# Self-attention kernel: p transposed in 32x32 blocks by VectorE and exchanged by DMA, in place of TensorE transposes

## Chip, core and metric

The kernel runs on one core of a Trainium2 chip. The metric is the device time of one execution in microseconds (us), the median of the runs shown; smaller is better.

## What is computed

x has shape (1024, 64, 128): `setup_inputs` draws 2048 batches of 64 rows of 128 numbers, float32. The four weights are 128x128.

```python
q = jnp.einsum('bmd,de->bme', x, Wq)
k = jnp.einsum('bmd,de->bme', x, Wk)
v = jnp.einsum('bmd,de->bme', x, Wv)
r = jnp.einsum('bmd,de->bme', x, Wr)
scores = jnp.einsum('bme,bne->bmn', q, k)
alphas = jax.nn.softmax(scores, axis=2)
new_e = jnp.einsum('bmn,bne->bme', alphas, v)
return jax.nn.relu(r + new_e)
```

(The first of these shapes is that of the reference's own constants; the array that is drawn has 2048 batches, and the kernel goes through all of them.)

## The kernel before

The 2048 batches are cut into 128 "pairs". A pair is two chunks (c = 0, 1) of 512 rows, each four tiles t of 128 rows, and a tile holds two batches of 64 rows. So one pair is 16 batches, 512 KB of x and 512 KB of output. Every engine runs its own program over the pairs, `step(n, k, r)`: the first eight steps are written out, then a loop goes over rounds of four pairs (r is the buffer, k the round), then the last steps are written out. The steps of different engines meet in semaphores alone, and each engine takes its work strictly in the order of its program.

For pair n the work is this.

- SyncE (its DMA queue, "SPq") loads x in 32x32 blocks into `x_in`, four DMAs of 128 KB per pair (`load`, L162), when the transposes of the pair that used the buffer are done (`reload`), and stores 512 KB of output (L177). Loads and stores share this one queue.
- VectorE (DVE) transposes the blocks (`transpose_x`, L412), which gives x transposed, `xt`. ScalarE (ACT) rounds it to fp32r (`xt_hi`, L338), and GpSimd (POOL) takes the rest (`xt_lo`, L493).
- TensorE (PE) forms t = G x with G from Wq and Wk (`project_t`, L219 to L221) and x[Wr Wv] (`product`, L232 to L237), in fp32r with high and low parts. ACT copies both out of PSUM (L344, L350).
- PE forms the scores in fp32 in 64x64 quadrants (`score`, L257), in two halves: in the first, row group a of the array works on chunk a, in the second on the other chunk. Between the two halves stands `attend` of pair n-3 in the order of pairs (L274: p times v, 64x64 quadrants, 128 columns); the second half waits for `s_begun` (the first has ended) and `att_begun` (chunk 0 of attend has).
- DVE takes the row maximum and subtracts it (L416, L423), ACT the exponential (L357), DVE the sum and its reciprocal (L428, L434), POOL multiplies (`normalise`, L502: `p_norm`). POOL also copies halves of v to the other partitions (`swap_v`, L523: `v_swapped`), since in a quadrant p and v must lie on the same partitions.
- p must be transposed for attend. PE does it by four matmuls with the identity (`transpose_p`, L285) into PSUM, and DVE copies the result to SBUF (`copy_pt`, L440: `p_t`).
- DVE adds x Wr (`add_residual`, L447), ACT takes the relu (`rectify`, L363).

PE's step n is: project_t(n+1) chunk 0, product(n) chunk 0, project_t(n+1) chunk 1, product(n) chunk 1, first half of score(n+1), attend(n-2), second half of score(n+1), transpose_p(n-1). Just ahead of the last matmul of product(n) it waits for all that the block behind it needs (`await_block`): `t_copied`, `shift_ready` of the pair before, `pt_copied`, `v_moved`, `y_added`. DVE's step n starts at `s_ready` (scores of pair n done): maximum, shift, add_residual(n-3) chunk 0, copy_pt(n-2), add_residual(n-3) chunk 1, sums, inverses, transpose_x(n+3) for both chunks. POOL's step n is swap_v(n-1), normalise(n), rest_of_x(n+3).

PSUM is full: `t_ps` and `prod` take two banks each, `parts` the four others, and each of its four banks holds a half of scores or transposed p beside a half of attend's results.

Of the kernel before, what the change touches and what calls it, by code (L numbers as in the profile page):

```python
# [6 lines left out]
def recommender_self_attention(  # L7
# [7 lines left out]
):  # L15

# [28 lines left out]
    x_blocks = x.flatten_outer_dims().rearrange("(c n i) (q j) -> c q i n j", n=C * T * Q, i=S, q=Q)  # L45
    out_chunks = out.flatten_outer_dims().rearrange("(c t p) d -> c p t d", p=P, t=C * T)

    with ExitStack() as ctx:
# [30 lines left out]
        p_t = sb("p_t", [P, 2, C, 2, P])  # L79
# [5 lines left out]


        parts = ps("parts", [P, 4, 2, 2 * D])
        s_ps = [parts[:, c, 0].rearrange("p (t m) -> p t m", t=T) for c in range(C)]
        pt_ps = [parts[:, 2 + c, 0].rearrange("p (h m) -> p h m", h=2) for c in range(C)]
        att_ps = [[parts[:, 2 * c + e, 1] for e in range(2)] for c in range(C)]  # L90
# [14 lines left out]
        x_loaded = [sem(f"x_loaded_{s}") for s in range(R)]  # L105
# [20 lines left out]
        pt_ready = sem("pt_ready")  # L126
        pt_copied = sem("pt_copied")
        att_begun = sem("att_begun")
        att_ready = sem("att_ready")
# [25 lines left out]
        @block.sync  # L155
        def _(sp):
            sp.dma_start(w_in[:, 0, :], Wq).then_inc(qk_loaded, 16)

            def load(n, r):

                for q in range(Q):
                    sp.dma_start(x_in[q * S:(q + 1) * S, r].rearrange("i c (n j) -> i (c n) j", j=S),  # L162
                                 x_blocks[n, q]).then_inc(x_loaded[r], 16)

            def load_quad(c, qs, loaded):

                for q in qs:
                    sp.dma_start(x_in[q * S:(q + 1) * S, 0, c].rearrange("i (n j) -> i n j", j=S),
                                 x_blocks[0, q][:, c * T * Q:(c + 1) * T * Q]).then_inc(loaded, 16)

            def reload(n, r):
                sp.wait_ge(xt_ready, (n - R) * C + C)
                load(n, r)
# [12 lines left out]
            load_quad(0, range(2), x_first)  # L186
            load_quad(1, range(Q), x_loaded[0])
            for n in range(1, R):
                load(n, n)
            run(sp, step, -3, PAIRS + 3)  # L190
            for s in range(R):
                sp.wait_ge(y_stored[s], 16 * len(range(s, PAIRS, R)))

        @block.tensor
        def _(pe):
            def keep_warm(n):

                for _ in range(n):
                    pe.matmul(att_ps[0][0][:, 0:P], warm[:], warm[:], start=True, stop=True)  # L199
# [5 lines left out]
            for n in range(2):  # L205
                last = pe.transpose(parts[:, 2, 0, n * D:(n + 1) * D], w_in[:, n, :], ident[:])
# [38 lines left out]
            def score(n, r, second, attended):  # L245

                if second:

                    pe.wait_ge(s_begun, n * 4 + 4)
                    if attended:  # L250
                        pe.wait_ge(att_begun, n * 4 - 8)
                    pe.sem_inc(s_resumed, 1)
                for t in range(T):
                    for a, b in QUARTERS:
                        c = a ^ second
                        d, rows = slice(a * M, (a + 1) * M), slice(t * P + b * M, t * P + (b + 1) * M)
                        last = pe.matmul(s_ps[c][b * M:(b + 1) * M, t], xt[d, r, c, rows], t_sb[d, r % 2, c, rows],  # L257
                                         start=not second and t == 0, stop=bool(second), skip_group_check=True)
# [9 lines left out]
            def attend(r, scored):  # L268
                for c in range(C):
                    for h in range(2):  # L270
                        for e, b in QUARTERS:
                            half = slice(e * M, (e + 1) * M)
                            v = ev[half, r, c, 1, e, h] if e == b else v_swapped[half, r, c, h]
                            last = pe.matmul(att_ps[c][e][b * M:(b + 1) * M, h * D:(h + 1) * D],  # L274
                                             p_t[half, r % 2, c, h, b * M:(b + 1) * M], v,
                                             start=c == 1 or not scored, stop=True, skip_group_check=True)
                            if h == 1:
                                last.then_inc(att_ready if c == 1 else att_begun, 1)

            def transpose_p(n, r):  # L280

                pe.wait_ge(p_ready, n + 1)
                for c in range(C):
                    for h in range(2):
                        last = pe.transpose(pt_ps[c][:, h], p_norm[:, r % 2, c, 2 * h:2 * h + 2].rearrange("p a b -> p (a b)"),  # L285
                                            ident[:])
                last.then_inc(pt_ready, 1)

            def step(n, k, r):
                scored, attended, transposed = exists(n + 1), past(n, 2) and exists(n - 2), past(n, 1) and exists(n - 1)  # L290
# [19 lines left out]
                if scored:  # L310
                    score(n + 1, (r + 1) % R, 0, attended)
                if attended:
                    attend((r - 2) % R, scored)
                if scored:
                    score(n + 1, (r + 1) % R, 1, attended)
                if transposed:
                    transpose_p(n - 1, (r - 1) % R)
# [4 lines left out]
        def _(act):  # L322
# [9 lines left out]
            act.copy(w_t[:].rearrange("p a b -> p (a b)"), parts[:, 2, 0]).then_inc(w_t_copied, 1)  # L332
# [26 lines left out]
            def rectify(n, k, r, c):  # L359
                act.wait_ge(y_added, n * C + c + 1)  # L360
                if c == 0 and past(n, R):
                    act.wait_ge(y_stored[r], k * 16)
                act.activation(y_out[:, r, c].rearrange("p h e d -> p e h d"),  # L363
                               y_pre[:, r % 2, c].rearrange("p e (h d) -> p e h d", h=2), ACT.Relu).then_inc(y_ready, 1)
# [38 lines left out]
        def _(dve):  # L403
            def transpose_x(n, k, r, c):
                if not past(n, 1) and c == 0:
                    dve.wait_ge(x_first, 64)
                elif c == 0 or not past(n, 1):
                    dve.wait_ge(x_loaded[r], k * 64 + 64)
# [5 lines left out]
            def maximum(n, r):  # L414
                dve.wait_ge(s_ready, n * 4 + 4)
                dve.tensor_reduce(row_max[:, r % 2], parts[:, 0:C, 0].rearrange("p c (t m) -> p c t m", t=T),  # L416
                                  AX.X, ALU.max).then_inc(max_ready, 1)

            def shift(n, r):
# [3 lines left out]
                dve.tensor_tensor(shifted[:, r % 2], parts[:, 0:C, 0].rearrange("p c (t m) -> p c t m", t=T),  # L423
# [12 lines left out]
            def copy_pt(n, r):  # L436
                dve.wait_ge(pt_ready, n + 1)
                if past(n, 2):
                    dve.wait_ge(att_ready, n * 4 - 4)
                dve.tensor_copy(p_t[:, r % 2].rearrange("p c h m -> p c (h m)"), parts[:, 2:4, 0]).then_inc(pt_copied, 1)  # L440

            def add_residual(n, r, c):

                dve.wait_ge(att_ready if c else att_begun, n * 4 + 4)
                if past(n, 2):
                    dve.wait_ge(y_ready, (n - 2) * C + c + 1)
                dve.tensor_tensor(y_pre[:, r % 2, c], parts[:, 2 * c:2 * c + 2, 1],  # L447
                                  ev[:, r, c, 0].rearrange("p e h d -> p e (h d)"), ALU.add).then_inc(y_added, 1)
# [11 lines left out]
            def step(n, k, r):  # L460
# [23 lines left out]
        def _(pool):  # L484
# [10 lines left out]
            def normalise(n, r):  # L495
                pool.wait_ge(inv_ready, n + 1)
                if past(n, 1):
                    pool.wait_ge(v_moved, n * 4)
                if past(n, 2):
                    pool.wait_ge(pt_ready, n - 1)  # L500
# [9 lines left out]
            def swap_v(n, r):  # L510


                if exists(n + 3):
# [3 lines left out]
                for c in range(C):  # L517
                    pool.wait_ge(prod_copied, (n * C + c) * 2 + 2)
                    for e in range(2):
                        if past(n, 1) or c or e:  # L520
                            pool.wait_ge(v_moved, n * 4 + c * 2 + e)
                        pool.sem_inc(v_awaited, 1)
                        pool.tensor_copy(v_swapped[e * M:(e + 1) * M, r, c], ev[(1 - e) * M:(2 - e) * M, r, c, 1, e])\  # L523
                            .then_inc(v_moved, 1)
# [38 lines left out]
```

## Time and profile before

| what | us |
|---|---|
| median of 3 runs | 901.07 |
| lowest and highest of them | 900.79, 901.29 |
| the profiled execution, its own time | 901.68 |
| span of its profile, first to last instruction | 899.9 |
| PE busy in the span | 886.2 (98%) |
| ACT, POOL, DVE busy | 732.4, 678.7, 675.4 |
| granted TensorE clock, mean | 0.998 of full |

The span leaves out 1.8 us of the profiled execution's own time. An engine's busy time is the union of its instructions' times; a TensorE matmul is shown with its pipeline's length, so that consecutive ones overlap, and what one costs is read from the starts of consecutive rows. A fp32 matmul of 64x64 or 128x128 stands in the trace as two records ("x32" are 16 matmuls in the code), one of fp32r or a transpose as one.

### The profile page before, as it was taken

How to read it: one execution, taken by the hardware profiler on the slowest of the kernel's cores; microseconds unless marked ns; L12 is line 12 of the kernel's file. 1: busy time of each engine (PE TensorE's matmuls, PEld its weight loads, DVE VectorE, ACT ScalarE, POOL GpSimd, SP SyncE). 2: the span in 40 equal slices, each digit the busy share in tenths (PEclk: the TensorE clock that was granted, in tenths of full speed). 3: DMA queues.
4: the chain of work that ended last, by engine and by line, in shares of the span. 5: the costliest groups of instructions: out<-in, count | busy, mean ns of one | idle time of the engine just before them, and what ended most of it. 6: DMA issues, size and time to landing. Idle time of an engine off the chain costs nothing.

```text
span 899.9 us, 45682 instructions
## 1 busy us (share of the span) xinstructions
PE 886.2 (98%) x16664; PEld 820.2 (91%) x16664; DVE 675.4 (75%) x1155; ACT 732.4 (81%) x1413; POOL 678.7 (75%) x1030
## 2 busy tenths in 40 slices
PE   8999999999999999999999999999999999999995
PEld 7999999999999999999999999999999999999994
DVE  5677777777777777777777777777777777777774
ACT  6888888887888888788878888887888888788874
POOL 4887777777777777777777777777777777777772
PEclk9999999999999999999999999999999999999999
DMA  9877777767776776777677677767776776777533
GB/s 157 142 156 167 148 147 153 166 140 155 158 153 143 156 167 140 151 155 160 142 155 163 147 147 155 164 140 153 157 156 145 157 163 141 150 158 157 120 94 120
DMA packets 666271, 134.95 MB, mean 150 GB/s; under 512 B 534656, under 2 KB 666240, under 8 KB 666240
## 3 DMA queue, kind: packets, MB, share of 16 engines
q1 hardware_dynamic: 664752, 134.19, 71.3%
q10 hardware_dynamic: 1488, 0.33, 0.2%
q8 instruction: 21, 0.34, 0.2%
q14 instruction: 10, 0.08, 0.0%
HBM read 67.37 MB, written 67.11 MB: 149 GB/s over the span
## 4 chain that ended last, share of the span: by engine, by line
PE 98%; ACT 1%; DVE 0%; POOL 0%; ACTq 0%; issue 0%; DVEq 0%
PE parts L257 16%; PE prod L232 14%; PE prod L237 13%; PE prod L233 13%; PE parts L274 12%; PE parts L285 8%; PE t_ps L219 7%; PE t_ps L221 7%; PE t_ps L220 7%; DVE y_pre L447 0%; POOL xt_lo L493 0%; ACT y_out L363 0%; PE parts L199 0%; ACT L330 0%; ACTq L325 0%
## 5 line engine op out<-in xcount | busy, mean ns | idle before, releaser
L493 POOL TENSOR_TENSOR xt_lo<-xt,xt_hi 128x512 fp32r<-128x512 f32 x255 | 323.8, 1292 | 92.7 <-ACT xt_hi L338 92.7
L232 PE MATMUL prod<-w_hi,xt_hi 128*128 128x256 f32 x1024 | 289.3, 283 | 0.7 <-ACT ev L350 0.7
L233 PE MATMUL prod<-w_lo,xt_hi 128*128 128x256 f32 x1024 | 288.5, 282 | 0.0
L237 PE MATMUL prod<-w_hi,xt_lo 128*128 128x256 f32 x1024 | 288.5, 282 | 0.0
L523 POOL COPY v_swapped<-ev 64x256 f32<-64x256 f32 x512 | 202.8, 396 | 100.1 <-POOL v_swapped L523 63.1
L350 ACT COPY ev<-prod 128x512 f32<-128x512 f32 x512 | 273.0, 588 | 0.9
L344 ACT COPY t_sb<-t_ps 128x512 f32<-128x512 f32 x256 | 150.3, 587 | 150.5 <-PE t_ps L221 149.7
L416 DVE TENSOR_REDUCE row_max<-parts 128x8 f32<-128x512 f32 x128 | 88.6, 692 | 188.0 <-PE parts L257 188.0
L232 PEld LDWEIGHTS prod<-w_hi,xt_hi 128*128 128x128 f32 x1024 | 194.0, 189 | 14.6 <-ACT ev L350 0.9
L233 PEld LDWEIGHTS prod<-w_lo,xt_hi 128*128 128x128 f32 x1024 | 194.3, 190 | 9.4
L237 PEld LDWEIGHTS prod<-w_hi,xt_lo 128*128 128x128 f32 x1024 | 194.5, 190 | 0.0
L257 PE MATMUL parts<-t_sb,xt 64*64 64x64 f32 x8192 | 177.3, 223 | 1.4 <-PE parts L257 0.8
L412 DVE STREAM_TRANSPOSE xt<-x_in 128x512 f32<-128x512 f32 x256 | 167.0, 690 | 14.6 <-DMA x_in<-in_r_x_dram 6.1
L447 DVE TENSOR_TENSOR y_pre<-parts,ev 128x512 f32<-128x512 f32 x256 | 174.3, 681 | 2.9 <-PE parts L274 2.9
L363 ACT ACTIVATE y_out<-y_pre 128x512 f32<-128x512 f32 x256 | 164.6, 643 | 4.1 <-DVE y_pre L447 4.1
L257 PEld LDWEIGHTS parts<-t_sb,xt 64*64 64x64 f32 x8192 | 146.5, 134 | 22.9 <-ACT t_sb L344 1.1
L502 POOL TENSOR_TENSOR p_norm<-probs,row_inv 128x256 f32<-128x256 f32 x256 | 151.5, 612 | 17.1 <-DVE row_inv L434 6.2
L338 ACT CAST xt_hi<-xt 128x512 fp32r<-128x512 f32 x256 | 146.9, 633 | 1.6 <-DVE xt L412 1.6
L274 PE MATMUL parts<-ev,p_t 64*64 64x128 f32 x2048 | 133.6, 269 | 2.9 <-DVE y_pre L447 2.9
L274 PE MATMUL parts<-v_swapped,p_t 64*64 64x128 f32 x2048 | 133.6, 270 | 0.0
L274 PEld LDWEIGHTS parts<-ev,p_t 64*64 64x64 f32 x2048 | 109.4, 133 | 3.5 <-DVE p_t L440 3.4
L219 PE MATMUL t_ps<-xt_hi,g_hi 128*128 128x512 f32 x256 | 111.9, 437 | 0.5 <-POOL xt_lo L493 0.5
(34 smaller groups left out, 982.1 us busy)
## 6 DMA issues: line engine op xcount, KB each, us to landing
out_dram<-y_out SPq DMA_DIRECT2D x128, 512.0 KB, 3.5
x_in<-in_r_x_dram SPq DMA_DIRECT2D x508, 128.0 KB, 2.7
x_in<-in_r_x_dram SPq DMA_DIRECT2D x6, 64.0 KB, 2.7
x_in<-in_r_x_dram ACTq DMA_DIRECT2D x2, 64.0 KB, 2.6
w_in<-in_L_rec_Wk_dram ACTq DMA_DIRECT2D x1, 64.0 KB, 2.0
w_in<-in_L_rec_Wq_dram SPq DMA_DIRECT2D x1, 64.0 KB, 2.3
w_in<-in_L_rec_Wr_dram ACTq DMA_DIRECT2D x1, 64.0 KB, 2.8
w_in<-in_L_rec_Wv_dram ACTq DMA_DIRECT2D x1, 64.0 KB, 3.0
```

The lines of the kernel that those rows point to most:

```text
L219: pe.matmul(t_ps[:, c], g_hi[:], xh, start=True, stop=False)
L232: pe.matmul(prod[:, h, e], xh, w_hi[:], start=True, stop=False)
L233: pe.matmul(prod[:, h, e], xh, w_lo[:], start=False, stop=False)
L237: last = pe.matmul(prod[:, h, e], xl, w_hi[:], start=False, stop=True)
L257: last = pe.matmul(s_ps[c][b * M:(b + 1) * M, t], xt[d, r, c, rows], t_sb[d, r % 2, c, rows], start=not second and t == 0, stop=bool(secon ...
L274: last = pe.matmul(att_ps[c][e][b * M:(b + 1) * M, h * D:(h + 1) * D], p_t[half, r % 2, c, h, b * M:(b + 1) * M], v, start=c == 1 or not s ...
L350: act.copy(ev[:, r, c, :, :, h].rearrange("p v e d -> p e v d"), prod[:, h].rearrange("p e (v d) -> p e v d", v=2)).then_inc(prod_copied, 1)
L363: act.activation(y_out[:, r, c].rearrange("p h e d -> p e h d"), y_pre[:, r % 2, c].rearrange("p e (h d) -> p e h d", h=2), ACT.Relu).then ...
L412: dve.transpose(xt[:, r, c], x_in[:, r, c]).then_inc(xt_ready, 1)
L447: dve.tensor_tensor(y_pre[:, r % 2, c], parts[:, 2 * c:2 * c + 2, 1], ev[:, r, c, 0].rearrange("p e h d -> p e (h d)"), ALU.add).then_inc( ...
L493: pool.tensor_tensor(xt_lo[:, r, c], xt[:, r, c], xt_hi[:, r, c], ALU.subtract).then_inc(xt_lo_ready, 1)
L523: pool.tensor_copy(v_swapped[e * M:(e + 1) * M, r, c], ev[(1 - e) * M:(2 - e) * M, r, c, 1, e])\
```

## The change

PE no longer transposes p. DVE transposes `p_norm` in 32x32 blocks twice, once into `p_t` and once into `p_off`. In each 64x64 square the two blocks on the diagonal are then right in `p_t`; the two others must change places, across partitions, and SyncE does this with four DMAs per pair (`swap_p`: 32 partitions x 8 tiles x 32 numbers, 32 KB each, from `p_off` into `p_t`). Attend waits for `p_moved`. Because a tile's p is now transposed within its own 64 partitions, in odd tiles (t = 1, 3) the scores are computed on exchanged halves of the partitions, so that every tile's v and p meet with only half of v swapped: `swap_v` has two copies of 64x512 in place of four of 64x256. PSUM no longer holds transposed p: scores have two banks of their own (`s_ps`), and attend's results two (`att_ps`), and attend is cut in two halves like score, the second waiting for `att_begun`. x is loaded for two pairs at a time, four DMAs of 256 KB every second step. The core of the diff:

```diff
-            def load(n, r):
+            def load(m, s):
 
                 for q in range(Q):
-                    sp.dma_start(x_in[q * S:(q + 1) * S, r].rearrange("i c (n j) -> i (c n) j", j=S),
-                                 x_blocks[n, q]).then_inc(x_loaded[r], 16)
+                    sp.dma_start(x_in[q * S:(q + 1) * S, 2 * s:2 * s + 2].rearrange("i r c (n j) -> i (r c n) j", j=S),
+                                 x_blocks[m, q]).then_inc(x_loaded[s], 16)
...
+            def swap_p(n, r):
+
+                sp.wait_ge(p_turned, n * 2 + 2)
+                for b in range(2):
+                    for j in range(2):
+                        of, to = b * M + (1 - j) * S, b * M + j * S
+                        sp.dma_start(p_t[to:to + S, r % 2, :, :, (1 - j) * S:(2 - j) * S].rearrange("p c t i -> p (c t) i"),
+                                     p_off[of:of + S, r % 2, :, :, j * S:(j + 1) * S].rearrange("p c t i -> p (c t) i"))\
+                          .then_inc(p_moved[r], 16)
...
             def step(n, k, r):
-                if exists(n + 3) and exists(n + 3 + R):
-                    reload(n + 3 + R, (r + 3) % R)
+                if past(n, 1) and exists(n - 1):
+                    swap_p(n - 1, (r - 1) % R)
+                if r % 2 == 0 and exists(n + 3) and exists(n + 3 + R):
+
+                    m, km, rm = at(n, k, r, 6)
+                    reload(n + 3, km * (R // 2) + rm // 2, rm // 2)
                 if exists(n - 3):
                     store(n - 3, (r - 3) % R)
...
                 for t in range(T):
-                    for a, b in QUARTERS:
-                        c = a ^ second
+                    for a, o in QUARTERS:
+                        c, b = a ^ second, o ^ t % 2
...
             def await_attend(n, k, r):
-                pe.wait_ge(pt_copied, n + 1)
-                pe.wait_ge(v_moved, n * 4 + 4)
+                pe.wait_ge(p_moved[r], k * 64 + 64)
+                pe.wait_ge(v_moved, n * 2 + 2)
                 if past(n, 1):
                     pe.wait_ge(y_added, n * C)
 
-            def attend(r, scored):
+            def attend(n, r, second):
+
+                if second:
+                    pe.wait_ge(att_begun, n * 4 + 4)
+                    pe.sem_inc(att_resumed, 1)
                 for c in range(C):
-                    for h in range(2):
-                        for e, b in QUARTERS:
-                            half = slice(e * M, (e + 1) * M)
-                            v = ev[half, r, c, 1, e, h] if e == b else v_swapped[half, r, c, h]
...
+                    for e in range(2):
+                        for o in range(2):
+                            h, b, half = o ^ second, o ^ e, slice(o * M, (o + 1) * M)
+                            v = v_swapped[half, r, c, h] if e else ev[half, r, c, 1, 0, h]
+                            last = pe.matmul(att_ps[b * M:(b + 1) * M, h, c, e * D:(e + 1) * D],
+                                             p_t[half, r % 2, c, 2 * h + e], v, start=True, stop=True)
...
-            def copy_pt(n, r):
-                dve.wait_ge(pt_ready, n + 1)
-                if past(n, 2):
+            def transpose_p(n, k, r):
+
+                dve.wait_ge(p_ready, n + 1)
+                if past(n, 2):
+                    dve.wait_ge(p_moved[(r - 2) % R], (k if r >= 2 else k - 1) * 64 + 64)
                     dve.wait_ge(att_ready, n * 4 - 4)
-                dve.tensor_copy(p_t[:, r % 2].rearrange("p c h m -> p c (h m)"), parts[:, 2:4, 0]).then_inc(pt_copied, 1)
+                for turned in (p_off, p_t):
+                    dve.transpose(turned[:, r % 2].rearrange("p c t m -> p (c t m)"),
+                                  p_norm[:, r % 2].rearrange("p c t m -> p (c t m)")).then_inc(p_turned, 1)
...
                 if exists(n - 3):
                     add_residual(n - 3, (r - 3) % R, 0)
-                if exists(n - 2):
-                    copy_pt(n - 2, (r - 2) % R)
-                if exists(n - 3):
                     add_residual(n - 3, (r - 3) % R, 1)
+                if past(n, 1) and exists(n - 1):
+                    transpose_p(*at(n, k, r, -1))
```

How this moves instructions shows best at three places. PE, from the end of product(n) to the next project_t, before (parts holds scores, attend's results and transposed p; a count is one of matmuls in the code):

```order
L237 MATMUL prod<-w_hi,xt_lo 128x256 [waits v_moved,pt_copied,y_added,shift_ready,t_copied]
L257 MATMUL parts<-t_sb,xt 64x64 x16
L274 MATMUL parts<-ev,p_t 64x128 x2
L274 MATMUL parts<-v_swapped,p_t 64x128 x2
...
L257 MATMUL parts<-t_sb,xt 64x64 [waits s_begun,att_begun]
L257 MATMUL parts<-t_sb,xt 64x64 x15
L285 MATMUL parts<-ident,p_norm 128x128 [waits p_ready]
L285 MATMUL parts<-ident,p_norm 128x128 x3
L219 MATMUL t_ps<-xt_hi,g_hi 128x512 [waits t_copied,xt_lo_ready]
```

The same place of PE's program in the changed kernel (s_ps are scores, att_ps attend's results):

```order
L253 MATMUL prod<-w_hi,xt_lo 128x256 [waits v_moved,p_moved_1,y_added,shift_ready,t_copied]
L271 MATMUL s_ps<-t_sb,xt 64x64 x16
L292 MATMUL att_ps<-ev,p_t 64x128 x2
L292 MATMUL att_ps<-v_swapped,p_t 64x128 x2
L292 MATMUL att_ps<-ev,p_t 64x128 x2
L292 MATMUL att_ps<-v_swapped,p_t 64x128 x2
L271 MATMUL s_ps<-t_sb,xt 64x64 [waits s_begun]
L271 MATMUL s_ps<-t_sb,xt 64x64 x15
L292 MATMUL att_ps<-ev,p_t 64x128 [waits att_begun]
L292 MATMUL att_ps<-ev,p_t 64x128
L292 MATMUL att_ps<-v_swapped,p_t 64x128 x2
```

The four transposes are gone, eight of the sixteen matmuls of attend have moved behind the second half of the scores, and they have a wait of their own; the wait ahead of the block is for the DMAs (`p_moved`) and no longer for DVE's copy.

DVE, one step, before:

```order
L416 TENSOR_REDUCE row_max<-parts 128x8
L423 TENSOR_TENSOR shifted<-parts,row_max 128x512
L447 TENSOR_TENSOR y_pre<-parts,ev 128x512
L440 COPY p_t<-parts 128x512
L447 TENSOR_TENSOR y_pre<-parts,ev 128x512
L428 TENSOR_REDUCE row_sum<-probs 128x8
L434 RECIPROCAL row_inv<-row_sum 128x8
L412 STREAM_TRANSPOSE xt<-x_in 128x512 x2
```

DVE, one step, in the changed kernel:

```order
L421 TENSOR_REDUCE row_max<-s_ps 128x8
L428 TENSOR_TENSOR shifted<-s_ps,row_max 128x512
L455 TENSOR_TENSOR y_pre<-att_ps,ev 128x512 x2
L448 STREAM_TRANSPOSE p_off<-p_norm 128x512
L448 STREAM_TRANSPOSE p_t<-p_norm 128x512
L433 TENSOR_REDUCE row_sum<-probs 128x8
L439 RECIPROCAL row_inv<-row_sum 128x8
L417 STREAM_TRANSPOSE xt<-x_in 128x512 x2
```

One copy from PSUM has gone and two transposes from SBUF to SBUF have come, ahead of the sums and of the transposes of x.

SyncE's queue in the loop of the changed kernel, a step that loads and the next, which doesn't (ISA rows are register work):

```order
L183 DMA p_t<-p_off 32x8x32 x4
L174 ISA
L163 ISA
L163 DMA x_in<-in_r_x_dram 32x64x32
L163 ISA
L163 DMA x_in<-in_r_x_dram 32x64x32
L163 ISA
L163 DMA x_in<-in_r_x_dram 32x64x32
L163 ISA
L163 DMA x_in<-in_r_x_dram 32x64x32
...
L189 DMA out_dram<-y_out 128x8x128
L179 ISA
L183 DMA p_t<-p_off 32x8x32 x4
```

Before, each step had four loads of half that size and a store, and no `p_t` in the queue; now a swap stands behind eight loads' worth of x and a store of 512 KB.

## Rows read from the trace of the kernel before

**Rows 1.** The page: busy time by engine, and the chain that ended last by engine.

```profile
PE 886.2 (98%) x16664; PEld 820.2 (91%) x16664; DVE 675.4 (75%) x1155; ACT 732.4 (81%) x1413; POOL 678.7 (75%) x1030
PE 98%; ACT 1%; DVE 0%; POOL 0%; ACTq 0%; issue 0%; DVEq 0%
```

**Rows 2.** Windows: length, busy time of each engine (count), clock, DMA share, GB/s.

```profile
400.00:428.00 28.00, 28.00 (x562) 26.01 (x557) 21.64 (x37) 23.30 (x46) 21.79 (x34) 1.00 0.71 150
```

**Rows 3.** Timeline of PE, 402 to 409: start, length, instruction, count.

```profile
402.12 0.47 PE L219 MATMUL t_ps<-xt_hi,g_hi 128*128 128x512 f32 x1
...
406.34 0.28 PE L237 MATMUL prod<-w_hi,xt_lo 128*128 128x256 f32 x1
406.55 0.69 PE L257 MATMUL parts<-t_sb,xt 64*64 64x64 f32 x32
407.07 0.28 PE L274 MATMUL parts<-ev,p_t 64*64 64x128 f32 x2
...
407.94 0.69 PE L257 MATMUL parts<-t_sb,xt 64*64 64x64 f32 x32
408.57 0.66 PE L285 MATMUL parts<-ident,p_norm 128*128 128x128 f32 x4
408.98 0.47 PE L219 MATMUL t_ps<-xt_hi,g_hi 128*128 128x512 f32 x1
```

**Rows 4.** Timeline of PE, an early step without attend and without transposes.

```profile
17.01 0.69 PE L257 MATMUL parts<-t_sb,xt 64*64 64x64 f32 x32
17.96 0.69 PE L257 MATMUL parts<-t_sb,xt 64*64 64x64 f32 x32 [0.26 <-PE parts L257]
18.58 0.50 PE L219 MATMUL t_ps<-xt_hi,g_hi 128*128 128x512 f32 x1
```

**Rows 5.** Timeline of PE, tail: end of attend(125), transposes, start of attend(127).

```profile
886.95 0.28 PE L274 MATMUL parts<-ev,p_t 64*64 64x128 f32 x2
...
887.17 0.66 PE L285 MATMUL parts<-ident,p_norm 128*128 128x128 f32 x4
...
892.46 0.33 PE L274 MATMUL parts<-ev,p_t 64*64 64x128 f32 x2 [1.48 <-DVE y_pre L447]
```

**Rows 6.** Timeline of DVE, one step.

```profile
401.89 0.69 DVE L416 TENSOR_REDUCE row_max<-parts 128x8 f32<-128x512 f32 x1 [1.31 <-PE parts L257]
...
403.83 0.68 DVE L440 COPY p_t<-parts 128x512 f32<-128x512 f32 x1
404.43 0.68 DVE L447 TENSOR_TENSOR y_pre<-parts,ev 128x512 f32<-128x512 f32 x1
...
406.03 1.30 DVE L412 STREAM_TRANSPOSE xt<-x_in 128x512 f32<-128x512 f32 x2
```

**Rows 7.** Who waited for whom, 400 to 456: us in total, times, longest.

```profile
DVE row_max L416 <- PE parts L257: 11.4, 8, 1.5
ACT t_sb L344 <- PE t_ps L221: 9.4, 8, 1.2
POOL xt_lo L493 <- ACT xt_hi L338: 5.4, 8, 0.7
```

**Rows 8.** Timeline of SyncE's queue, the loads of one step.

```profile
400.78 2.41 SPq L162 DMA_DIRECT2D x_in<-in_r_x_dram  x4
```

**Rows 9.** Windows: loads alone (10 to 15), stores alone (880 to 885).

```profile
10.00:15.00 5.00, 3.57 (x73) 2.37 (x73) 2.45 (x5) 2.88 (x7) 2.51 (x2) 1.00 1.11 176
880.00:885.00 5.00, 4.27 (x114) 4.00 (x105) 3.06 (x5) 2.66 (x6) 1.98 (x5) 1.00 0.36 106
```

**Rows 10.** Line L162, the 508 loads of 128 KB: issue to landing.

```profile
DMA to landing us min/median/max: 2.1/2.7/4.2
```

**Rows 11.** Groups by line: the copies of v on POOL.

```profile
L523 POOL COPY v_swapped<-ev 64x256 f32<-64x256 f32 x512 | 202.8, 396 | 100.1 <-POOL v_swapped L523 63.1
```

**Rows 12.** Timeline of ACT, the rounding of x in the same step.

```profile
400.86 1.15 ACT L338 CAST xt_hi<-xt 128x512 fp32r<-128x512 f32 x2
```

More of the change, by code:

```diff
@@ L78, in recommender_self_attention @@
         p_norm = sb("p_norm", [P, 2, C, T, M])
-        p_t = sb("p_t", [P, 2, C, 2, P])
+        p_off = sb("p_off", [P, 2, C, T, M])
+        p_t = sb("p_t", [P, 2, C, T, M])
         y_pre = sb("y_pre", [P, 2, C, 2, 2 * D])
@@ L84, in recommender_self_attention @@
         prod = ps("prod", [P, 2, 2, 2 * D])
[L87 to L90, printed above, removed]
+        s_ps = ps("s_ps", [P, C, 2 * T, M])
+        att_ps = ps("att_ps", [P, 2, C, 2 * D])
         qk_loaded = sem("qk_loaded")
@@ L104, in recommender_self_attention @@
         x_first = sem("x_first")
-        x_loaded = [sem(f"x_loaded_{s}") for s in range(R)]
+        x_second = sem("x_second")
+        x_loaded = [sem(f"x_loaded_{s}") for s in range(R // 2)]
+        p_moved = [sem(f"p_moved_{s}") for s in range(R)]
         v_awaited = sem("v_awaited")
@@ L180, in step @@
             def step(n, k, r):
-                if exists(n + 3) and exists(n + 3 + R):
-                    reload(n + 3 + R, (r + 3) % R)
+                if past(n, 1) and exists(n - 1):
[3 more added lines that the diff above has]
+                    reload(n + 3, km * (R // 2) + rm // 2, rm // 2)
                 if exists(n - 3):
                     store(n - 3, (r - 3) % R)
[L186 to L189, printed above, removed]
+            load_first(0, 1, range(2), x_first)
+            load_first(1, 1, range(Q), x_second)
+            load_first(2, 2, range(Q), x_loaded[0])
+            load(1, 1)
             run(sp, step, -3, PAIRS + 3)
@@ L198, in keep_warm @@
                 for _ in range(n):
-                    pe.matmul(att_ps[0][0][:, 0:P], warm[:], warm[:], start=True, stop=True)
+                    pe.matmul(att_ps[:, 0, 0, 0:P], warm[:], warm[:], start=True, stop=True)
             pe.wait_ge(warm_ready, 1)
@@ L205, in _ @@
             for n in range(2):
-                last = pe.transpose(parts[:, 2, 0, n * D:(n + 1) * D], w_in[:, n, :], ident[:])
+                last = pe.transpose(t_ps[:, 1, n * D:(n + 1) * D], w_in[:, n, :], ident[:])
             last.then_inc(w_t_ready, 1)
@@ L280, in transpose_p @@
[L280 to L287, printed above, removed]
+                    for e in range(2):
[4 more added lines that the diff above has]
+                                             p_t[half, r % 2, c, 2 * h + e], v, start=True, stop=True)
+                            if c == 1:
+                                last.then_inc(att_ready if second else att_begun, 1)
@@ L289, in step @@
             def step(n, k, r):
-                scored, attended, transposed = exists(n + 1), past(n, 2) and exists(n - 2), past(n, 1) and exists(n - 1)
+                scored, attended = exists(n + 1), past(n, 2) and exists(n - 2)
                 def await_block():
@@ L309, in step @@
                     await_block()
[L310 to L317, printed above, removed]
+                for second in range(2):
+                    if scored:
+                        score(n + 1, (r + 1) % R, second)
+                    if attended:
+                        attend(n - 2, (r - 2) % R, second)
             run(pe, step, -1, PAIRS + 2)
@@ L404, in transpose_x @@
             def transpose_x(n, k, r, c):
[L405 to L408, printed above, removed]
+                if not past(n, 1):
+                    dve.wait_ge(x_second if c else x_first, 64)
+                elif c == 0:
+                    dve.wait_ge(x_loaded[r // 2], k * 64 + 64)
                 if past(n, R):
@@ L516, in swap_v @@
                     pool.wait_ge(p_ready, n + 1)
[L517 to L524, printed above, removed]
+                for o in range(2):
+                    if o:
+                        pool.wait_ge(v_moved, n * 2 + 1)
+                    pool.sem_inc(v_awaited, 1)
+                    pool.tensor_copy(v_swapped[o * M:(o + 1) * M, r], ev[(1 - o) * M:(2 - o) * M, r, :, 1, 1])\
+                        .then_inc(v_moved, 1)
             def step(n, k, r):
```

51 lines of the change are left out of this document (23 added, 28 removed).

## Prediction

> **What bounds the kernel now.** I read the page's busy times and its chain first: PE is busy for 98% of the span, and 98% of the chain that ended last is PE's own work [rows 1]. Then the windows of the middle: PE has no idle time at all there, the clock is full, and the other three engines are busy for 77 to 83% [rows 2]. So a pair costs what PE's program costs. Two starts of the same instruction give it: 402.12 and 408.98, that is 6.86 us a pair [rows 3]. The waits of the same stretch say how far the others are behind: over its eight pairs DVE idles 11.4 us for the scores (1.43 a pair), ACT 9.4 (1.18), POOL 5.4 (0.68) [rows 7]. These are the margins into which the change moves work, and the DMA share of 0.71 [rows 2] is the fourth.
>
> **PE: what goes.** The block from the first half of the scores to the next project_t takes 408.98 - 406.55 = 2.43 us: first half 0.52, attend 0.87, second half 0.63, transposes 0.41 [rows 3]. The 0.63 is 0.52 and 0.11 for going from 64x64 quadrants to the full array; at the end of attend the same step can be seen apart: within it one row of a kind follows the other by 0.11 (0.87 over eight), and the next kind comes 0.22 behind the last [rows 5]. In the changed kernel the matmuls of scores and attend are as many and of the same size, on the same quadrants: 0.52 + 0.44 + 0.52 + 0.44 + 0.11 = 2.03. Straight behind quadrants the first projection takes 0.50, behind transposes 0.47 [rows 4, 3]: 0.03 more, 2.06. Saving: 0.37 us a pair, so 6.49.
>
> The bounds are those of the waits inside. A wait for the first half of the scores with nothing in between costs 17.96 - 17.01 - 0.52 = 0.43 us [rows 4]. Half of attend, 0.44, now lies in between, which just covers it; chunk 1 of attend, as long, covered the same kind of wait (`att_begun`) before, and no idle time stands ahead of the second half [rows 3]. The new wait for `att_begun` has 0.52 of scores over it. I take nothing for both; if each let 0.05 through, the saving would be 0.27, and if there is some gain, since the banks of scores and attend are apart now, it ends at the 0.41 of the transposes themselves.
>
> **DVE: what comes.** A step takes from 401.89 to 407.33, 5.44 us [rows 6]. The copy of p (0.60 from its start to the next) goes. Two transposes come, and the pair of them for x takes 1.30 of which the second starts 0.6 after the first; in a row of others each is worth 0.6 to 0.65. I take 1.22: 5.44 - 0.60 + 1.22 = 6.06, against 6.49. Margin 0.43. Its bounds are 1.2 and, if nothing overlapped and each waited 0.15 for its semaphores, 1.7: 6.54, which would be DVE as the bound at about today's gain.
>
> ACT has 5.68 of work and margin 0.8. It rounds x at 400.86, 5.6 us into a PE step that began at 395.26, one period before 402.12 [rows 12, 3]; the first transposed x will be there 6.06 - 0.61 = 5.4 after DVE's start, which is some 0.3 ahead of PE's, so nothing moves. POOL has 6.18 [rows 7] and loses two of its four copies with their gaps; a copy of twice the width lies between 396 and 792 ns [rows 11], and even at the latter two fewer gaps of 0.16 leave it under 5.9. I count both at nothing: their cover is PE's step of 6.49.
>
> **The queue: what comes.** Loads alone moved 176 GB/s with the DMA engines full [rows 9]; a pair's 0.524 MB is then 3.0 us of DMA time. Stores alone, 106 GB/s at a share of 0.36, are 0.524 MB / 106 x 0.36 = 1.8 us. Together 4.8, and 0.71 x 6.86 = 4.9 says the same. The swap moves 4 x 32 KB in pieces of 128 bytes like the loads: a quarter of a load's pieces, 0.75 us if a piece between two places of SBUF costs what one from HBM does. No row shows such a transfer. Below, it could cost half of that; above, I go to four times, 3.0. The sum at 0.75 is 5.6 of 6.49, 87%.
>
> Can it be late? The worst is the swap behind the loads. Count from DVE's step n (even), 0. x of pair n+3 is transposed at 6.1, then SyncE issues four double loads: 6.0 us of DMA, to 12.1. The store behind them is 1.8: 13.9. p(n) is turned at 6.49 + 3.84 = 10.3, and the swap is done behind the store at 14.7. A load lands at the least 2.1 after its issue [rows 10], of which 0.75 is its own; so 1.35 more: 16.0. SyncE's own time fits under it (0.6 for an issue with its register work [rows 8]). Attend(n) is two PE steps on: PE's step starts 0.3 after DVE's, and the wait stands 406.34 - 402.12 = 4.2 into it [rows 3]: 2 x 6.49 + 0.3 + 4.2 = 17.5. Margin 1.5 us. So the swap is hidden; its cover is those two steps.
>
> One rule of the skill speaks against this. The Trainium skill, "DMA: Bandwidth & Descriptors", Rules for kernel authors, has small transfers under 64 KB as mostly overhead, about 2 us fixed each. Taken by turns, four of 32 KB would be 8 us a pair by that page (an estimate), and 126 x (8 - 6.86) = 144 us slower. The trace has no turns: four loads are issued in 2.41 us [rows 8] and each lands in 2.7 [rows 10]; one after another they would need 10.8 of a step of 6.86. So I leave it only the small chance of the last rival.
>
> **Ends.** At the start x of pair 2 must wait for pair 3 in the same load: 2.1 MB at 176 GB/s from 2 us on is 14, landed by 15.3, and DVE wants it at 14.7; at most 0.6. At the tail 5.5 us lie between the end of attend(125) and attend(127) [rows 5]; now it is 0.3 to the adds, 1.2 for them, 1.3 for two transposes, some 1.2 for the issues and 2.1 to land, 6.1: 0.6 more, and 0.2 I add for the adds that also have to be done. Together 1.4.
>
> **Sum.** 126 x 0.37 = 46.6, less 1.4, is 45.2. The profiled execution took 901.68, so 856.5; the median of the runs is 0.6 below it: 855.9. Predicted 856.
>
> **The rivals.**
> - (B) Part of it comes back, 0.17. DVE at 6.54 or a little over, PE waiting for a first half of scores or of attend (0.05 to 0.25 a pair), or a swap that lands 2 us late: since the wait is two steps on, each us beyond the margin costs 0.5 a pair. 866 to 897, say 872. For it: the DVE margin is 0.43, the cover of `s_begun` 0.44 for 0.43. Against: the equal cover before.
> - (C) Slower, 0.08: the DMA engines become the bound. Decides where the swap's DMA time passes 6.86 - 4.87 = 2.0 us a pair, 2.7 times a load's pieces. At three times, 4.87 + 2.25 = 7.12, 126 x 0.26 = 33: 934. For it: loads alone do fill the engines [rows 9], and swaps share their queue. Against: 87% by the equal price.
> - (D) No change, 0.02: B and C meet at 901 by accident.
> - (E) The forecast, 0.73: 850 to 866, 856.
>
> Faster 0.73 + 0.17 = 0.90, within 0.2% (about what a measurement of this kernel can tell from no change) 0.02, slower 0.08. The range: 850 at the low end, the forecast's own; above, it takes in the nearer two thirds of B: 850 to 885. The forecast's own is 850 to 866.
>
> **What would show it.** L235 to L235 on PE 6.49 apart; no row of idle PE time; the block 2.06. DVE waiting for scores about 0.4 a pair, and a row of two transposes of p at 1.3. The swaps landing about 2.5 us after issue at odd steps and 4 or more behind loads; DMA share 0.87. Wrong if PE waits for `p_t<-p_off`, if the swap's landing exceeds 5 us, or if DVE has no idle time left.

## The result and the profile after

The changed kernel takes 913.91 us (median of 4, 911.37 to 914.85) against 901.18 us for the one before: ratio 1.0137, 95% interval 1.0116 to 1.0158. It is slower; 856 was forecast, with a range up to 885.

The page of the changed kernel: busy time by engine, and the chain that ended last, by engine (SPq is SyncE's queue) and by line. They answer to [rows 1].

```profile
PE 860.2 (94%) x16152; PEld 767.7 (84%) x16152; DVE 749.7 (82%) x1283; ACT 738.3 (81%) x1413; POOL 632.8 (69%) x774
SPq 80%; issue 9%; PE 9%; DMA 1%; DVE 0%; ACT 0%; DVEq 0%; ACTq 0%
SPq L183 37%; SPq L163 29%; SPq L189 12%; PE att_ps L292 2%; PE s_ps L271 2%; PE prod L253 1%; PE prod L248 1%; PE prod L249 1%; PE t_ps L235 1%; DMA p_t<-p_off 1%; SPq L169 1%; PE t_ps L236 1%; PE t_ps L237 1%; SPq L149 0%; SPq L179 0%
```

PE does 26 us less than before, and is no longer the bound. 80% of the chain is SyncE's queue: not the transfers (DMA has 1%), but the instructions that start them. 37% are the exchanges (L183), 29% the loads (L163), 12% the stores (L189).

The windows of the changed kernel, as in [rows 2]:

```profile
400.00:428.00 28.00, 26.95 (x535) 24.11 (x530) 23.80 (x41) 23.38 (x46) 20.19 (x25) 1.00 0.87 173
```

PE idles 1.05 us in 28, at full clock, and the DMA share is 0.87, the number that was forecast. The timeline of PE around three starts of a step:

```profile
401.32 0.49 PE L235 MATMUL t_ps<-xt_hi,g_hi 128*128 128x512 f32 x1
...
406.32 0.36 PE L253 MATMUL prod<-w_hi,xt_lo 128*128 128x256 f32 x1 [0.61 <-DMA p_t<-p_off]
406.61 0.69 PE L271 MATMUL s_ps<-t_sb,xt 64*64 64x64 f32 x32
...
407.56 0.69 PE L271 MATMUL s_ps<-t_sb,xt 64*64 64x64 f32 x32
408.07 0.33 PE L292 MATMUL att_ps<-ev,p_t 64*64 64x128 f32 x2
...
408.67 0.50 PE L235 MATMUL t_ps<-xt_hi,g_hi 128*128 128x512 f32 x1
...
415.18 0.50 PE L235 MATMUL t_ps<-xt_hi,g_hi 128*128 128x512 f32 x1
```

Against [rows 3]: a step without a wait takes 415.18 - 408.67 = 6.51 us (6.86 before), and the block from the scores to the next projection 408.67 - 406.61 = 2.06, to the hundredth the sum of the forecast. The other step takes 7.35: PE stands ahead of the last matmul of product for the exchange. The mean of the two is 6.93, more than 6.86.

SyncE's queue over the same two pairs, against [rows 8]:

```profile
400.16 1.42 SPq L189 DMA_DIRECT2D out_dram<-y_out  x1
401.72 3.02 SPq L183 DMA_DIRECT2D p_t<-p_off  x4
404.93 0.45 SPq L189 DMA_DIRECT2D out_dram<-y_out  x1
405.89 2.76 SPq L183 DMA_DIRECT2D p_t<-p_off  x4
409.03 4.55 SPq L163 DMA_DIRECT2D x_in<-in_r_x_dram  x4
413.86 1.42 SPq L189 DMA_DIRECT2D out_dram<-y_out  x1
```

From store to store 13.70 us pass, and 12.20 of them are the first five of these groups; the rest are register work and short waits. The queue is never free for long. By line, the least, the median and the longest time of one such instruction in ns, for exchanges, loads and stores (the durations are of the queue's instruction, not of the transfer); behind the exchanges stands their time from issue to landing:

```profile
L183 SPq DMA_DIRECT2D p_t<-p_off x512: 585/617/1725, 25.9 to 902.8; - x171
DMA to landing us min/median/max: 1.9/2.0/3.6
L163 SPq DMA_DIRECT2D x_in<-in_r_x_dram x252: 349/1152/2679, 7.4 to 853.4; - x126
L189 SPq DMA_DIRECT2D out_dram<-y_out x128: 372/601/2603, 40.9 to 909.4; - x128
```

An exchange lands soon, 2.0 us after its issue in the median. But it takes 0.6 us to issue. What made this so, and why a load takes 1.15, is what the runs had to tell.

### The profile page after: what moved, and what is told of

The parts are those of the page before. It is cut to its first block, busy times and chain, and to the rows that moved or that the text cites. A ratio compares the mean times of both kernels' runs of the same rounds, so it can differ in the third digit from the quotient of the medians.

```text
span 913.1 us, 43947 instructions
## 1 busy us (share of the span) xinstructions
PE 860.2 (94%) x16152; PEld 767.7 (84%) x16152; DVE 749.7 (82%) x1283; ACT 738.3 (81%) x1413; POOL 632.8 (69%) x774
## 4 chain that ended last, share of the span: by engine, by line
SPq 80%; issue 9%; PE 9%; DMA 1%; DVE 0%; ACT 0%; DVEq 0%; ACTq 0%
SPq L183 37%; SPq L163 29%; SPq L189 12%; PE att_ps L292 2%; PE s_ps L271 2%; PE prod L253 1%; PE prod L248 1%; PE prod L249 1%; PE t_ps L235 1%; DMA p_t<-p_off 1%; SPq L169 1%; PE t_ps L236 1%; PE t_ps L237 1%; SPq L149 0%; SPq L179 0%
## 5 line engine op out<-in xcount | busy, mean ns | idle before, releaser
L253 PE MATMUL prod<-w_hi,xt_lo 128*128 128x256 f32 x1024 | 293.5, 287 | 36.1 <-DMA p_t<-p_off 31.2
L355 ACT COPY ev<-prod 128x512 f32<-128x512 f32 x512 | 278.8, 587 | 42.0 <-PE prod L253 41.1
L421 DVE TENSOR_REDUCE row_max<-s_ps 128x8 f32<-128x512 f32 x128 | 88.5, 692 | 127.7 <-PE s_ps L271 127.7
L531 POOL COPY v_swapped<-ev 64x512 f32<-64x512 f32 x256 | 156.0, 609 | 41.6 <-POOL v_swapped L531 21.3
L271 PE MATMUL s_ps<-t_sb,xt 64*64 64x64 f32 x8192 | 178.3, 224 | 1.4 <-PE s_ps L271 0.8
L455 DVE TENSOR_TENSOR y_pre<-att_ps,ev 128x512 f32<-128x512 f32 x256 | 163.7, 681 | 7.5 <-PE att_ps L292 7.5
L292 PE MATMUL att_ps<-ev,p_t 64*64 64x128 f32 x2048 | 162.9, 275 | 6.6 <-DMA p_t<-p_off 5.8
L271 PEld LDWEIGHTS s_ps<-t_sb,xt 64*64 64x64 f32 x8192 | 147.3, 135 | 22.6 <-ACT t_sb L349 1.1
L292 PE MATMUL att_ps<-v_swapped,p_t 64*64 64x128 f32 x2048 | 160.8, 276 | 0.0
L292 PEld LDWEIGHTS att_ps<-ev,p_t 64*64 64x64 f32 x2048 | 111.9, 135 | 8.0 <-DMA p_t<-p_off 6.3
```

The costliest lines, as they stand in the source:

```text
L253: last = pe.matmul(prod[:, h, e], xl, w_hi[:], start=False, stop=True)
L271: last = pe.matmul(s_ps[o * M:(o + 1) * M, c, t], xt[d, r, c, rows], t_sb[d, r % 2, c, rows], start=not second and t == 0, stop=bool(secon ...
L292: last = pe.matmul(att_ps[b * M:(b + 1) * M, h, c, e * D:(e + 1) * D], p_t[half, r % 2, c, 2 * h + e], v, start=True, stop=True)
L355: act.copy(ev[:, r, c, :, :, h].rearrange("p v e d -> p e v d"), prod[:, h].rearrange("p e (v d) -> p e v d", v=2)).then_inc(prod_copied, 1)
L455: dve.tensor_tensor(y_pre[:, r % 2, c].rearrange("p h (e d) -> p h e d", e=2), att_ps[:, :, c].rearrange("p h (e d) -> p h e d", e=2), ev[ ...
```

## Theories

Theory 1: SyncE's program is the bound. It does one thing after another: it issues, and where the queue has no room it stands until the DMA engines have done enough. Theory 2: the DMA engines are the bound, since 1024 pieces of 128 bytes a pair were added to 4096 (the forecast's rival C). Theory 3: PE or DVE were slowed by the change.

## Experiments

Each ratio is to the kernel before, measured beside the run.

**No exchange.** The swap DMAs are left out, and attend waits for DVE:

```diff
-                if past(n, 1) and exists(n - 1):
-                    swap_p(n - 1, (r - 1) % R)
-                pe.wait_ge(p_moved[r], k * 64 + 64)
+                pe.wait_ge(p_turned, n * 2 + 2)
```

> Leaves out the exchange: no swap DMAs are issued, attend waits for DVE's transposes instead, and takes off-diagonal blocks of p that were not exchanged. Theory 1 (SyncE's issue time is the bound: 2.9 us of swaps, 2.3 of loads, 0.9 of stores a pair with its waits make up the 6.93 us of a pair) and theory 2 (the DMA engines are the bound) both expect PE to be the bound again: its step without a wait is 6.51 us, so 913 - 128 x 0.42 and 3 us less at the tail, 855 to 860. If PE's own program or DVE had been slowed by the change (theory 3), it stays above 870.

858.49 us against 900.02, ratio 0.9533 (0.9517 to 0.9549). PE is busy all the time from 400 to 456, and the DMA share is 0.79:

```profile
400.00:456.00 56.00, 56.00 (x1118) 50.73 (x1118) 50.04 (x86) 48.60 (x95) 42.84 (x52) 1.00 0.79 169
```

Theory 3 is out: PE's program with all else that the change brought is worth 41.5 us, near the 45.2 forecast. DVE still waits for the scores at each step, if by less than in [rows 7]:

```profile
DVE row_max L419 <- PE s_ps L269: 4.8, 9, 0.6
```

**Two of four exchanges.** `for j in range(1)` in `swap_p`, and waits for 32.

> Leaves out two of the four exchanges of each pair (p_moved waits for two), so a part of p stays unexchanged. Theory 1: SyncE's two pairs fall from 13.86 by 4 x 0.65 to 11.3 us, below PE's 13.0, so PE is the bound: 857 to 863. Theory 2 (bound by the pieces that the DMA engines move): half of the exchange's pieces are gone, so half of the 56 us come back: 880 to 890.

860.02 us, ratio 0.9552 (0.9536 to 0.9568): nearly all of it comes back, not half, as theory 1 had it. But this run doesn't rule out theory 2, whose 880 to 890 were put too high. By the windows the DMA engines work for 0.79 x 6.51 = 5.1 us a pair without the exchange and for 0.87 x 6.93 = 6.0 with it. Half of the exchange is then about 0.45 us, as much as the 0.42 by which a pair was over PE's 6.51, and a bound by pieces would have given nearly all back too.

**Four small exchanges.** Each moves one tile in eight:

```diff
-                        sp.dma_start(p_t[to:to + S, r % 2, :, :, (1 - j) * S:(2 - j) * S].rearrange("p c t i -> p (c t) i"),
+                        sp.dma_start(p_t[to:to + S, r % 2, 0:1, 0:1, (1 - j) * S:(2 - j) * S].rearrange("p c t i -> p (c t) i"),
```

> Issues all four exchanges, but each moves one tile of eight, 32 x 1 x 32, so the other tiles of p stay unexchanged. Theory 1, with an issue time that belongs to the instruction and not to its pieces: 0.6 us each as before, time 905 to 915. Theory 2: the pieces are nearly gone, time as without exchange, 855 to 865. If the issue time goes with the pieces, the rows show issues of 0.3 to 0.4 and the time is 860 to 875.

877.83 us, ratio 0.9763 (0.9733 to 0.9793): between the two, so both theories missed as they were put. With an eighth of the pieces and as many issues, 19.3 us more than without the exchange stay, of 55.4. The number of issues counts, but not alone. SyncE's queue shows why: four rounds of two pairs, from its store at 410.48 to the one at 462.62, take 13.04 us each, in place of 13.70, and that is just what PE needs (2 x 6.51). A part of the 19.3 is at the start: in the first 100 us PE idles 8.5, and 3.7 without the exchange.

**The price of an issue by itself.** A kernel that only issues DMAs on SyncE, each when the one before has landed, so on an empty queue:

> Computes nothing of the reference: it only issues DMAs on SyncE, eight of each form, each after the one before has landed, to price issue and landing. Theory 1: SBUF to SBUF 32x8x32 takes 0.6 us to issue as in the changed kernel, and 32x1x32 within 0.1 of it; a load of 32x32x32 from HBM 0.3 to 0.45. Theory 2: with nothing else in the queue the exchange issues in 0.3 to 0.4, since the 0.6 came from full queues.

By line: loads from HBM of 32x32x32, 32x64x32 and 32x8x32; then from SBUF to SBUF 32x8x32, 32x1x32 and 32x32x32; then a store of 128x8x128 (least, median, most in ns).

```profile
L59 SPq DMA_DIRECT2D a<-in_r_x_dram x8: 311/312/400, 5.2 to 20.6; - x8
L63 SPq DMA_DIRECT2D a<-in_r_x_dram x8: 311/312/312, 22.8 to 42.9; - x8
L67 SPq DMA_DIRECT2D a<-in_r_x_dram x8: 311/312/312, 45.8 to 57.6; - x8
L71 SPq DMA_DIRECT2D b<-a x8: 585/585/738, 59.4 to 72.8; - x8
L75 SPq DMA_DIRECT2D b<-a x8: 507/507/562, 74.7 to 86.4; - x8
L79 SPq DMA_DIRECT2D b<-a x8: 585/586/633, 88.1 to 104.7; - x8
L87 SPq DMA_DIRECT2D out_dram<-y x8: 372/372/404, 119.3 to 141.8; - x8
```

Two facts. A load's price doesn't go with its pieces: 256, 1024 or 2048 of them, 0.312 each. And a DMA between two places of SBUF costs nearly twice as much to issue, 0.585 with 256 or 1024 pieces. The exchange's 0.6 are thus its own; theory 2's 0.3 to 0.4 missed. In the changed kernel a load's 1.15, and the 1.42 of a store right behind loads, are three to four times their own: the rest is time that SyncE stands, which means that the instruction lasts longer than it does on an empty queue. Issued on an empty queue, two pairs would be 8 x 0.585 + 4 x 0.312 + 2 x 0.372 = 6.7 us, half of the 13.7.

**Single loads.** The changed kernel with the loads of before, `load(n, r)`, four of 128 KB a step.

> The changed kernel with the loads of before: four of 128 KB each step. Computes all. Theory 1 (SyncE's issuing is the bound, swaps at 0.6 us each, plus the time that it stands still on a full queue behind double loads): without the bursts a pair costs SyncE 2.6 + 2.4 + 0.5 + 0.5 = 6.0 to 6.4 us, under PE's 6.51: 860 to 875, faster than both. Theory 2 (the DMA engines' work as a whole, 83% of their time): nothing of it changes, 905 to 920. Theory 1b (only the number of issues counts, 28 per two pairs now against 18 before... that is four more loads for each two pairs at 0.3 each): SyncE grows by 0.6 us a pair, 980 or more.

910.3 us, ratio 1.0104 (1.0088 to 1.0119). I expected 860 to 875 and missed. Its queue, one pair:

```profile
401.37 3.14 SPq L182 DMA_DIRECT2D p_t<-p_off  x4
404.81 2.58 SPq L163 DMA_DIRECT2D x_in<-in_r_x_dram  x4
407.57 0.44 SPq L188 DMA_DIRECT2D out_dram<-y_out  x1
408.43 2.77 SPq L182 DMA_DIRECT2D p_t<-p_off  x4
```

3.14 + 2.58 + 0.44 are 6.16 us, and the register work between makes it 7.06 here; over the 13 pairs from 401.37 to 490.61 it is 6.86 a pair, above PE's 6.51. I had put the exchanges at 2.6 and the gaps at 0.5; in the first three pairs they are 2.8 to 3.1 and 0.7 to 0.9. The chain in this stretch is SyncE's queue again.

**The store on ScalarE.**

```diff
                 if exists(n - 3):
                     rectify(*at(n, k, r, -3), 1)
+                    store(n - 3, (r - 3) % R)
```

> The changed kernel with the output's DMA issued by ScalarE behind its second relu instead of by SyncE. Computes all. Theory 1: SyncE loses 0.45 and 1.42 us of its 13.86 for two pairs, 12.0, under PE's 13.0; ScalarE gains 0.4 a pair on 5.7: PE is the bound, 858 to 866. Theory 2: the DMA engines move as much as before, 905 to 920.

897.76 us, ratio 0.9965 (0.9954 to 0.9976): again far from the expected 858 to 866. Its queue:

```profile
399.54 2.55 SPq L183 DMA_DIRECT2D p_t<-p_off  x4
402.43 6.00 SPq L163 DMA_DIRECT2D x_in<-in_r_x_dram  x4
408.56 7.18 SPq L183 DMA_DIRECT2D p_t<-p_off  x8
416.05 5.78 SPq L163 DMA_DIRECT2D x_in<-in_r_x_dram  x4
```

What SyncE waited for, first in the changed kernel, then in this one (us in total, times, longest):

```profile
SPq L183 <- DVE p_t L448: 16.7, 7, 3.7
```

```profile
SPq L183 <- DVE p_t L447: 43.9, 50, 5.7
```

SyncE is no longer full: it waits 43.9 us for DVE where it waited 16.7. But four double loads at once now hold it for 6.00 us, 1.5 each; that is the pace at which the DMA engines did loads alone (3.0 a pair by [rows 9]). The exchange of one pair stands behind them and goes out with the next pair's, eight in a row, too late for PE.

**Both.** Single loads, and the store on ScalarE.

> Both edits: single loads, and the store issued by ScalarE. Computes all. Theory 1: SyncE has 5.5 us a pair, PE is the bound with more margin: 857 to 862, not more than 1% away from the better of the two alone. Theory 2: 905 to 920.

868.97 us, ratio 0.9647 (0.9634 to 0.9661), faster than both kernels. The two edits are worth 4 and 16 us apart and 45 us together.

**Double loads alone, in the kernel before.**

> One part of the change alone: the kernel before, with x loaded two pairs at a time. Computes all. Theory 1: SyncE has time to spare without swaps (3 us of 6.86 a pair), so nothing changes: 900 to 903. If the double loads by themselves bring x too late or slow other work, it is slower than 905.

900.60 us, ratio 1.0001 (0.9992 to 1.0010): where nothing on the queue is urgent, its standing costs nothing.

**Two double loads in each step.** The four are no longer issued together:

```diff
-                    reload(n + 3, km * (R // 2) + rm // 2, rm // 2)
+                    reload(n + 3, km * (R // 2) + rm // 2, rm // 2, range(2))
+                if r % 2 == 1 and exists(n + 2) and exists(n + 2 + R):
+                    m, km, rm = at(n, k, r, 5)
+                    reload(n + 2, km * (R // 2) + rm // 2, rm // 2, range(2, Q))
```

> The changed kernel with its four double loads issued two in each step instead of four in every second. Computes all. Theory 1 as it stands now (SyncE's program is a serial sum: the time that it stands in loads at the pace of the DMA engines, 3.0 us a pair, then four exchanges of 0.6, then the store): the sum is the same, 895 to 912. If only the burst (8 loads' worth at a time) made the exchange late, it is gone, and the time is 860 to 875.

897.87 us, ratio 0.9964 (0.9951 to 0.9976), as the serial sum had it. In this run the store, behind loads at each step, takes 1.21 to 1.30:

```profile
399.63 2.96 SPq L183 DMA_DIRECT2D p_t<-p_off  x4
402.96 1.63 SPq L163 DMA_DIRECT2D x_in<-in_r_x_dram  x2
404.87 1.21 SPq L189 DMA_DIRECT2D out_dram<-y_out  x1
406.21 3.12 SPq L183 DMA_DIRECT2D p_t<-p_off  x4
```

**The same, with the store on ScalarE.**

> The same with the store issued by ScalarE. Computes all. Serial sum without the store 2.4 + 3.0 to 3.4 and some register work, under 6.5: PE is the bound, 862 to 875, as with single loads and the store on ScalarE. If the earlier gap between the two kernels with the store on ScalarE (898 and 869) came from the size of a load and not from the burst, it stays at 890 or more.

862.49 us, ratio 0.9571 (0.9555 to 0.9587): the fastest of the kernels that compute all. One step of its queue, and a window of it:

```profile
399.51 3.23 SPq L183 DMA_DIRECT2D p_t<-p_off  x4
402.93 2.76 SPq L163 DMA_DIRECT2D x_in<-in_r_x_dram  x2
406.19 3.19 SPq L183 DMA_DIRECT2D p_t<-p_off  x4
```

```profile
400.00:456.00 56.00, 55.99 (x1116) 50.50 (x1116) 49.92 (x87) 49.36 (x95) 42.26 (x52) 1.00 0.93 180
```

PE is busy for 55.99 of 56 us while the share of the DMA engines is 0.93 (as in the kernel with both edits above), more than in the changed kernel. That ends theory 2: 0.87 was no ceiling. It also parts burst from serial sum. Against the store on ScalarE with the burst (897.76) only the placing of the loads differs, 35 us; against the spread loads with the store on SyncE (897.87) only the store does, 35 us too. Each alone leaves the exchange late.

**The exchange on ScalarE.**

> The changed kernel with the four exchanges of a pair issued by ScalarE ahead of its rounding of x. Computes all. Theory 1 (the 0.6 us belong to the engine that issues): ScalarE has 5.7 us of work and gets 2.4 to 2.6 more, 8.2 to 8.4 a pair, and becomes the bound: 1060 to 1090. If the 0.6 were only time that SyncE spends on a queue full of loads, ScalarE's own queue is free, an issue costs 0.1 to 0.3 and the time is 860 to 890.

1000.04 us, ratio 1.1098 (1.1080 to 1.1117). The direction is theory 1's, the size isn't: 60 us less than the least expected. Its timeline:

```profile
406.77 0.59 ACTq L365 DMA_DIRECT2D p_t<-p_off  x1
406.80 0.60 ACT L343 COPY ev<-prod 128x512 f32<-128x512 f32 x1
...
407.39 1.97 ACTq L365 DMA_DIRECT2D p_t<-p_off  x3
409.54 1.15 ACT L331 CAST xt_hi<-xt 128x512 fp32r<-128x512 f32 x2 [1.61 <-issue]
```

The issues cost the same 0.59 on another engine's own queue, without loads in it. But ScalarE is still at work on what it had when the first goes out, so 1.6 of the 2.6 us are idle time, not 2.4. That ScalarE alone is the bound of this kernel isn't shown.

**Long pieces.** The same loads in number and bytes, read in runs of 8 KB, so that x lies wrongly in its tile:

```diff
-                                 x_blocks[m, q]).then_inc(x_loaded[s], 16)
+                                 x_runs[m, q]).then_inc(x_loaded[s], 16)
```

> The changed kernel with the same number of loads of the same bytes, but each of a load's 32 partitions reads 8 KB in one piece in place of 64 pieces of 128 bytes, so x lies wrongly in its tile and the result isn't that of the reference. SyncE issues as many DMAs as the changed kernel. If the number of issues alone bounded it (exchanges at 0.6, loads at 1.1 whatever the queue holds), the time stays at 905 to 915. If SyncE stands in its loads and in the store behind them because the DMA engines haven't done the pieces yet, loads fall to 0.3 to 0.4 and stores to 0.4 to 0.5 each, SyncE's two pairs to 5.2 + 1.4 + 0.9 + 1.6 = 9.1 us, and PE is the bound: 857 to 862.

862.87 us, ratio 0.9578 (0.9562 to 0.9594), 0.9 above the range. Its loads and stores on the queue:

```profile
L164 SPq DMA_DIRECT2D x_in<-in_r_x_dram x252: 310/326/1452, 7.0 to 803.0; - x126
L184 SPq DMA_DIRECT2D p_t<-p_off x512: 585/612/2033, 22.1 to 850.7; - x171
L190 SPq DMA_DIRECT2D out_dram<-y_out x128: 373/417/1529, 38.4 to 857.5; - x128
```

A load's 1152 ns are 326, near its price on an empty queue, and the store's 601 are 417; the exchange's 612 have hardly moved from 617. So SyncE's 13.7 us are shown to be of two kinds: the price of issues, which goes with their number and is highest for the exchanges, and standing in loads and stores, which goes with the pieces that the DMA engines have to do. That the room in the queue is what SyncE stands for is inferred from this and from the pace of the loads. While SyncE stands it doesn't issue an exchange that is ready. Taking away enough of either kind makes PE the bound again: two of the four exchanges, or the standing.

## Why the prediction was wrong

- *PE's block 2.06, step 6.49.* Measured 2.06 and 6.51. The two waits inside, taken at nothing, cost nothing.
- *DVE 6.06.* Its step in the changed kernel starts at 408.37 and its last transpose of x ends at 414.39, 6.02, with idle time ahead of the next. Right, as were ACT and POOL taken at nothing (a copy of v is 609 ns, within its bounds).
- *The DMA engines' share 0.87.* The number agrees by luck. The forecast had 5.6 us of DMA work in a step of 6.49; measured are 0.87 x 6.93 = 6.0, and the kernel that does reach a step of 6.5 has a share of 0.93. The exchange takes about 0.9 of DMA work a pair, not 0.75 (6.0 against the 5.1 without it).
- *Landing about 2.5 us after issue, behind loads 4 or more, wrong if over 5.* The median is 2.0 and the longest 3.6. What makes an exchange late comes ahead of its issue.
- *"SyncE's own time fits under it (0.6 for an issue with its register work)".* This step failed. The only row it rested on was four loads in 2.41 us, and it was never made a sum for a pair as PE's and DVE's were. At the tail I even counted some 1.2 us for four exchanges; they take 2.8 to 3.0 in the rows above. And the loads were followed through the DMA engines to 12.1, but not the time for which they hold SyncE. Done with what the runs showed, two pairs are 5.8 for exchanges, 4.55 for loads, 1.9 for stores and 1.5 between them: 13.7, 6.9 a pair, against PE's 6.5. The forecast's margin of 1.5 us for the exchange was one of transfers; the queue that starts them had none, and PE waited for it, 2 x 0.42 us in two pairs.
- *Rival C, slower, 0.08.* The sign was C's, its mechanism wasn't: it needed 2.0 us of DMA work for the exchange, about 0.9 were measured, and the DMA engines weren't the bound. That the queue's program could be one is a case that the forecast didn't have, though one row of the trace of before shows the standing. Its early loads, 20 one behind the other, take 0.84 us each:

```profile
9.43 16.74 SPq L162 DMA_DIRECT2D x_in<-in_r_x_dram  x20
```

- *Ends 1.4.* Both ends cost more. In its first 100 us PE idles 3.7 before and without the exchange, but 9.1 in the changed kernel, where at most 0.6 more was expected. At the tail the forecast had 6.1 us in place of 5.5; from the last matmuls of attend(125), at 897.04, to attend(127) it is 7.75, with 3.37 for the four issues. PE waits 3.87 us for the last exchange:

```profile
904.79 0.48 PE L292 MATMUL att_ps<-ev,p_t 64*64 64x128 f32 x2 [3.87 <-DMA p_t<-p_off]
```

The waits of the changed kernel's PE, whole span:

```profile
PE prod L253 <- DMA p_t<-p_off: 31.2, 54, 2.6
PE att_ps L292 <- DMA p_t<-p_off: 5.8, 2, 3.9
```

The forecast set the rule of the Trainium skill for small transfers aside because loads overlap in the trace. Their transfers do; their issues on one queue follow one another in every trace here. The 2 us that the forecast gives with this rule stand in another section of that page of the Trainium skill (Anatomy of one DMA), as a fit for DMAs that GpSimd issues. Taken by turns they would have made 144 us; the kernel is 13 us slower. The Trainium skill, "DMA: Bandwidth & Descriptors", Issuing engines are not separate DMA queues, says that issuing from several engines saves only the sequencer's time, usually small relative to the DMA itself. The runs agree with what is saved. Small it isn't here: the four issues of an exchange take 2.8 to 3.0 us and one lands in 2.0, and moving the store off SyncE, with the loads spread, took 897.87 to 862.49.

## What to carry to other kernels

A queue that issues DMAs is an engine with a program of its own: sum its issues per iteration as for any other, with a price by kind of transfer and the time in which it stands. Something urgent and small doesn't belong behind something large that can wait; spread the large ones, and give the stores to another engine's queue, if that engine has the time. Here it took both: either alone left 898, and the exchange itself on ScalarE's queue made it 1000. An engine's share of the span says little about a queue, since issues aren't counted as busy; look for "SPq" in the chain.

## What the runs showed of the hardware that was not expected

- On an empty queue, issuing a DMA from SBUF to SBUF takes 0.585 us on SyncE with 256 or 1024 pieces (0.507 with one run of 128 bytes per partition), and a load from HBM 0.312 with 256, 1024 or 2048. A store of 128x8x128 takes 0.372, and one of 32x8x32 takes 0.316. On ScalarE's queue an exchange's issue is 0.59 as well.
- On a queue that isn't empty an issue can last much longer (a load of 2048 pieces 0.35 to 2.68 us in the changed kernel), and it holds everything behind it.
- The DMA engines kept a share of 0.93 from 200 to 800 us in the fastest complete kernel, with PE busy for 599.94 of the 600.

The second of a pair's four exchanges often takes longer to issue than the others, about 1.05 us in the changed kernel. With nothing else in the queue it doesn't: of 32 exchanges issued in fours by the kernel that only issues, none took more than 0.613. Why it is the second stays open, and so does the part of the time of the kernel with the exchange on ScalarE that the idle time before the rounding doesn't account for.
